# Clamped attention: the scores of a key head's two query heads as 64-row products on the two halves of the array

**Profile.** The page is one execution under the profiler, slowest core; times in us unless marked ns, Lnnn a source line. Parts: engine busy times, 40 slices in busy tenths (PEclk is TensorE's granted clock), DMA queues, the critical chain, the costliest instruction groups (busy, mean ns, idle before and its releaser), DMA issues. The chain is left out here.

```text
span 1626.8 us, 36711 instructions
## 1 busy us (share of the span) xinstructions
PE 1534.0 (94%) x12495; PEld 916.9 (56%) x12509; DVE 1057.2 (65%) x1619; ACT 874.6 (54%) x1910; POOL 338.7 (21%) x623
## 2 busy tenths in 40 slices
PE   9999998999999997998989999879999999989596
PEld 4444443444444444674868999724444444446396
DVE  6777788888888854748553111278888888726511
ACT  3222225888888883742632111238888888856232
POOL 1412221111111111020202444141111111100153
PEclk9999999999999999999989999999999999999799
DMA  6587763554554547100048999845545545222074
GB/s 213 178 209 233 217 177 82 90 90 77 90 88 77 91 93 183 35 1 1 2 146 272 327 315 318 262 80 95 93 78 87 89 79 88 48 24 83 29 231 131
DMA packets 158311, 207.46 MB, mean 128 GB/s; under 512 B 32135, under 2 KB 130434, under 8 KB 151158
## 3 DMA queue, kind: packets, MB, share of 16 engines
q1 hardware_dynamic: 149429, 199.99, 49.1%
q0 software_dynamic: 6720, 4.31, 1.6%
q10 hardware_dynamic: 2064, 1.87, 0.4%
HBM read 165.95 MB, written 41.39 MB: 127 GB/s over the span
## 5 line engine op out<-in xcount | busy, mean ns | idle before, releaser
L1339 DVE TENSOR_REDUCE top<-ps 128x1 f32<-128x1024 f32 x504 | 588.5, 1218 | 95.5 <-PE ps L1172 95.4
L1303 ACT ACTIVATE probs<-ps 128x512 f32<-128x512 f32 x1024 | 557.6, 601 | 132.1 <-PE ps L1204 121.4
L1204 PE MATMUL ps<-qst,kst 128*128 128x256 bf16 x2048 | 317.6, 276 | 4.8 <-ACT probs L1303 3.5
L1218 PE MATMUL ps_o<-probs,vst 128*32 128x256 f32 x4096 | 274.9, 386 | 1.4 <-ACT probs L1303 1.4
L1204 PEld LDWEIGHTS ps<-qst,kst 128*128 128x128 bf16 x2048 | 158.0, 98 | 205.8 <-ACT probs L1303 162.6
L1172 PE MATMUL ps<-kst,qst 64*128 64x512 bf16 (+1 forms) x519 | 170.6, 387 | 11.2 <-DVE top L1339 6.1
L1218 PEld LDWEIGHTS ps_o<-probs,vst 128*32 128x32 f32 x4096 | 107.0, 109 | 99.9 <-issue 41.5
L1172 PE MATMUL ps<-kst,q1st 64*128 64x512 bf16 x488 | 160.6, 386 | 0.0
L402 POOL COPY vst<-vall 128x512 f32 (+1 forms) x64 | 39.1, 611 | 555.3 <-PE ps_o L1218 552.2
L2437 PE MATMUL ps_h<-xe,vall 128*128 128x80 f32 x1024 | 149.7, 265 | 0.0
L2437 PEld LDWEIGHTS ps_h<-xe,vall 128*128 128x128 f32 x1024 | 136.3, 191 | 0.1
(11 more groups left out here) (458 smaller groups left out, 2126.7 us busy)
## 6 DMA issues: line engine op xcount, KB each, us to landing
kst<-kd SPq DMA_DIRECT2D x372, 128.0 KB
kd<-probs SPq DMA_DIRECT2D x64, 384.0 KB, 3.0
vall<-in_L_ffn_wg_dram SPq DMA_DIRECT2D x32, 512.0 KB
vall<-in_L_ffn_wu_dram SPq DMA_DIRECT2D x32, 512.0 KB
vall<-in_L_ffn_wd_dram SPq DMA_DIRECT2D x32, 512.0 KB
w<-in_L_ffn_w_dram SPq DMA_DIRECT2D x16, 1024.0 KB
vd<-square_weights SPq DMA_DIRECT2D x16, 512.0 KB, 4.1
vall<-vd SPq DMA_DIRECT2D x16, 512.0 KB, 6.5
```

What stands on the lines that cost most here:

```text
L1204: mm = pe.matmul(ps2[:, scores[u], x, :], kst[:, m, kt * P:(kt + 1) * P], qst[:, m, :], start=True, stop=True)
L1218: mm = pe.matmul(ps_o[32 * j:32 * j + 32, :], vst[:, b, kt, :], probs[:, (kt // 2) % SLOTS, kt % 2, :], start=(kt < 4), stop=(kt >= KT - 4 ...
L1303: nc.scalar.activation(probs[:, u % SLOTS, :, :], ps2[:, scores[u], :, :], ACT.Exp).then_inc(probs_ready, 1)
L1339: v.tensor_reduce(top[:, b, qt, c:c + 1], ps1[:, u % 2, :], AX, ALU.max).then_inc(mx, 1)
```

**Old kernel.**

| quantity | value |
|---|---|
| time, median of 3 runs | 1625.29 us (1622.54 to 1626.94) |
| profiled execution, own time / span | 1628.63 / 1626.8 us |
| PE, PEld, DVE, ACT, POOL busy, whole span | 94%, 56%, 65%, 54%, 21% |
| units of clamped attention, first scores to last sums | 768.5 to 822.2 us of the span |
| PE busy in 786 to 804 us, granted clock | 18.00 of 18.00 us, 1.00 |
| ACT, DVE busy in 786 to 804 us | 10.38, 10.65 us |
| idle of the weight loads before the first sums (at 778.64 us) | 0.55 us, clock stays full |

**Computes.**

```python
H, QH, DH = (8, 16, 64)
SOFTCLAMP = 50.0
q = _mh_rmsnorm(q, q_gamma)
k = _mh_rmsnorm(k, k_gamma)
g = QH // H
q = q.reshape(b, H, g, n, DH)
sim = jnp.einsum('bhgid,bhjd->bhgij', q, k)
sim = jnp.tanh(sim / SOFTCLAMP) * SOFTCLAMP
sim = sim * DH ** (-0.5)
sim = jnp.where(causal, neg, sim)
attn = jax.nn.softmax(sim, axis=-1)
out = jnp.einsum('bhgij,bhjd->bhid', attn, v)
```

**Change tried.** In `scores` the products no longer take all 128 rows. Each is taken over the 64 rows of one query head, rows 0 to 63 or 64 to 127, and the loops are exchanged, so the two heads' products for one key tile follow each other and lie on different halves of the array's rows. The number of products (4 for each unit) and their columns stay, as does all else, the zeros in `kcur` included.

```diff
-                    for g in range(2):
-                        pe.matmul(ps_s[n % 2][:, g, 0:S], kcur[:, n % 2, g, 0:P], qT[:, h, b * S:(b + 1) * S],
-                                  start=True, stop=True)
-                        mm = pe.matmul(ps_s[n % 2][:, g, S:S + P], kcur[:, n % 2, g, P:S], qT[:, h, b * S + P:(b + 1) * S],
-                                       start=True, stop=True)
+                    for kt in range(QT):
+                        columns = slice(0, S) if kt == 0 else slice(S, S + P)
+                        for g in range(2):
+                            rows = slice(g * DC, (g + 1) * DC)
+                            mm = pe.matmul(ps_s[n % 2][:, g, columns], kcur[rows, n % 2, g, kt * P:(kt + 1) * P],
+                                           qT[rows, h, b * S + kt * P:(b + 1) * S], start=True, stop=True)
                     mm.then_inc(scored, 1)
```

**Forecast.** A loop through three engines, 5.48 us for two units, was taken to bound the clamped attention, with TensorE close behind. Saving 0.24 us per unit gives 3.3 us over 14 units, 3.6 with the ends: 1621.7 us, between 1618.6 and 1625.2.

**Outcome.** The kernel needs nearly the same time, 0.26% less.

The changed kernel takes 1619.07 us (median of 9 runs, 1617.22 to 1622.4) against 1623.17 us for the kernel before in 9 runs (1620.88 to 1627.24). The ratio is 0.9974, with a 95% interval of 0.9963 to 0.9985: 4.1 us, or 0.26%, less, and 2.4 to 6.0 us less by the interval. The forecast was 3.6 us less. It named 1621.7 us, which it took from 1625.29 us, the median of the kernel before in its first 3 runs. In 9 runs that median is 2.1 us lower, so most of the 2.6 us between 1621.7 and 1619.07 us lies there and not in the change.

The account below looks back on a forecast made before the run.

Parts of the forecast that it names:

- the loop and not TensorE alone sets the pace: Clamped attention: a chain through three engines takes 5.48 us for two units, 2.74 us each; TensorE's own work is little less.
- the rival with up to 6 us: Clamped attention: were TensorE alone the limit, up to 6 us would go; no chance of its own given.
- the loop loses 0.47 us: Clamped attention: shorter scores take 0.47 us from the loop of two units, so 0.24 us from each unit.
- Scores to tanh: Clamped attention, start of a unit's scores to its tanh: falls from 1.62 to about 1.15 us, an estimate.
- The sums' slot on TensorE: Clamped attention: sums hold TensorE 1.33 us before scores of the unit after next can start.
- the forecast's overlap of each product with the next one: Score products: each second pass overlaps the next product's first, so four products cost five passes and not eight.
- The way to a slower kernel: Clamped attention: slower loads after idle, at the start and in steady gaps, without overlap of halves: 1628 us; no separate chance.
- its first sign: Before the first sums: fillers end sooner, so the idle there grows from 0.55 us towards 1 us.
- The forecast's 1628 us: Whole kernel's time if twelve loads take 2.28 instead of 1.42 us after idles and the halves do not overlap.
- some tenths: Ends of the clamped attention stage: some tenths of a us saved beside the 3.3 us of the steady units.
- 14 steady units: Clamped attention: 14 units in steady pace save 3.3 us.

**Why the time came out as forecast, with two terms of the sum off that cancelled.**

The main cause: in the clamped attention the two query heads' score products, each on its own half of the array's rows, run beside each other. That shortens the way from the start of a unit's scores to its tanh from 1.62 to 0.97 us. The pace of the stage is set by a loop of two units over TensorE, ScalarE and VectorE, which fell from 5.48 to 4.99 us, so the pace fell from 2.737 to 2.484 us. Over the 15 units between first and last sums that is 3.80 us, and with 0.33 us at the two ends it is 4.13 us in the trace, against 4.10 us between the medians (1623.17 and 1619.07 us; 2.4 to 6.0 us by the interval). With all four products of a unit on one half the gain is not only gone: the kernel took 1627.05 us, ratio 1.0026, pace 2.962 us.

**That the loop and not TensorE alone sets the pace: right, shown from both sides.** The forecast said that TensorE looks full, yet scores, tanh, exp, mask and sums of one unit, with TensorE free again only then for the unit after next, already need 5.48 us for two units. The trace before the change had the slack in it: from scores to sums TensorE took 1.31 us in one unit (790.95 to 792.26) and 1.51 us in the other (788.11 to 789.62), where the sums started 0.06 us after the mask had ended (at 789.56, the row below), so 0.20 us of every 5.48 was a wait. With 15 unused products of about 0.11 us each added to the changed kernel the pace stayed at 2.485 us (1618.49 us in all). With VectorE's mask cut from 0.69 to 0.17 us, to one column of each diagonal tile, and nothing of TensorE's work changed it fell to 2.323 us (1615.65 us in all). The same cut in the kernel before brought it only from 2.737 to 2.634 us, as TensorE's own 2.65 us lay just behind the loop. So the rival with up to 6 us, TensorE alone as the limit, did not hold. The two runs with the short mask show what the change is worth once TensorE is the limit: 0.31 us a unit instead of 0.25.

```profile
788.87 0.69 DVE L2134 TENSOR_TENSOR probs<-probs,consts 128x512 f32<-128x512 f32 x1 [1.22 <-ACT probs L2011]
```

**That the loop loses 0.47 us: right in sum (0.49), wrong in its terms.** The overlap was taken 0.18 us too small and the price of the change of tile size was left out, 0.15 us. That the two nearly cancel is luck, and the time came out as near as it did because of it.

- Scores to tanh was forecast at 1.15 us and is 0.97. The forecast took from the self attention (eight float32 matmuls of 256 columns in 1.13 us) that a product's second pass overlaps the next product's first, so that four products cost five passes. The halves in fact overlap wholly. The changed kernel's eight records last 0.92 us, and the same eight on one half last 1.57 us; the difference, 0.65 us, is one half's four passes at the pace of one record: two of 256 columns at about 0.21 us and two of 128 at about 0.11. The self attention's 1.13 us fits that as well: four passes of 0.21 us, a first load of 0.11 us that nothing hides and the pipeline's end. That one duration could not tell the two readings apart, and the forecast took the wrong one. The records in the same trace could have: the self attention's scores start at 672.35 us, and in 672.42 to 672.60 us, before one pass of 0.21 us and its load are over, two of them are already under way (the fence below this list).
- The sums' slot on TensorE was left at 1.33 us by the forecast and is 1.48 us. A change between products of 128 and 64 rows has a price. It can be read without the overlap in the run with all products on one half: 1.49 us for sums instead of 1.33, and 1.50 us for scores instead of 1.31, 0.35 us a unit. The Trainium skill says of this, in TensorEngine Tiling (Array Packing), section Tiling Modes, that changing the tiling mode drains the engine; the traces agree, with 0.16 and 0.19 us for the two changes. It also says in TensorE: Matmul & The Clock Gate, section Why this matters for your kernels, that a product of 32 rows takes the same time alone as one of 128 and that the gain is concurrency; our 64 rows on one half agree, since 128 rows lasted about as long (scores to tanh 1.61 us against 1.62).

```profile
L1494 PE MATMUL ps_s<-kT,qm 32*128 32x256 f32 x2 | 0.5, 478 | 0.0
```

**That the two heads' products must stand next to each other in the program: wrong, and the forecast's overlap of each product with the next one implied it.** With 64 rows and the old order, first both key tiles of one head and then both of the other, the kernel took 1618.25 us, ratio 0.9972, as much as the change. The order alone, with 128 rows, gave 1622.11 us, ratio 1.0005, and the old pace of 2.737 us. In the old order the second head's two records of 256 columns were under way before the first head's of 128 had begun, though they come later in the program. With 128 rows the same order ran as the program has it. The page TensorE: Matmul & The Clock Gate of the Trainium skill states in Part 3, under The mechanism, that matmuls start and end strictly in program order; this trace shows otherwise for products on different halves, and the measurement decides. How far apart in the program two such products may lie was not tried.

**The way to a slower kernel did not come, though its first sign did.** The forecast's 1628 us needed a clock that falls at the start of the stage and in the steady gaps, and no overlap of the halves; it gave no working for that price. The idle time before the first sums grew from 0.55 to 0.91 us, about as forecast, but the twelve loads after it still took 1.41 us, at a granted clock of 1.00. Only before the last sums did the clock fall, as it had before: an idle of 0.94 us, granted clock 0.77 in 812.94 to 814.00 us and 0.50 after, twelve loads in 2.14 us instead of 2.28. The gaps of 0.43 us before every other sums cost no clock: it was 1.00 over the 37.26 us from first to last sums.

**The end effects.** The forecast put "some tenths" beside 14 steady units. Fifteen periods lie between first and last sums, and the ends gave 0.19 and 0.14 us. The count of 14 where there are 15 made the forecast 0.2 us too small.

**What to carry to other kernels.**

Products of 64 rows that are padded with zeros to 128 can share the array; what counts is that they lie on different halves of the rows. In this batch of four products their order could be left as it was; a longer batch was not tried. Subtract the price of going to the other tile size and back (0.35 us for each pair of changes here, against 0.64 us gained), so it should pay to gather many such products between two changes, which no run here tried, and not to put them all on one half, which cost 0.26% here. Then look for the loop that returns over the other engines: here TensorE was busy 39.96 of the 41.06 us between first and last sums before the change (97%) and still was not what bound the pace, and a shorter mask on VectorE could give up to 0.16 us a unit more (2.484 to 2.323 us).

**What the runs showed of the hardware that was not expected.**

- Float32 products on the two halves of the rows ran in full side by side: eight records in 0.92 us, against 1.57 us on one half.
- They did so against the order of the program: with one head's products all issued first, the pace was 2.492 us, against 2.484 us with the heads alternating.
- Going from 128-row to 64-row products lengthened the slot before by 0.15 to 0.16 us (the first 64-row load starts together with its matmul, at 784.49, where the first 128-row load at 788.11 came 0.06 us before its matmul), and the way back another 0.19 us, measured with all products on one half.
- An idle of 0.91 us at the start of the stage did not lower the clock, and one of 0.94 us at its end was followed by 0.77 and 0.50. With the mask cut short the idle at the end was 0.71 us in the changed kernel and 0.89 us in the kernel before, and the clock stayed at 1.00. With an idle of 0.92 and 0.93 us at the end (the unused products added; the loops put back) the twelve loads took 1.60 and 1.61 us instead of 2.14, as the clock stayed at 1.00 for their first 0.98 us and more. What tells these cases apart the runs do not show.
